# A convolution and recurrence layer on 8 cores: other engines for the batch statistics and for a cast

## The edit

The cast of the scaled tokens (the high part) moves from ScalarE to VectorE. The second norm becomes a scalar_tensor_tensor that also sums its products along the free axis. ScalarE squares the projections of both images in PSUM in one instruction, which also sums them. The two bn_stats and the bn_aggr are gone; every 14 steps a tensor_reduce adds up the sums, one tick later than the aggregate stood. After the first pass the mean comes from a product of the centered weight with the summed tokens, and the variance from the mean square less the squared mean. The projection of a step now waits for the squares of the step before, of both images at once.

```diff
...
         xs = carve(XSLOTS * 2 * TOK).rearrange("p (s i t) -> p s i t", s=XSLOTS, i=2)
         uh = carve(3 * 2 * TN // 2).bitcast(F16).rearrange("p (k i t) -> p k i t", k=3, i=2)
         ul = carve(3 * 2 * TN // 2).bitcast(F16).rearrange("p (k i t) -> p k i t", k=3, i=2)
-        zstat = carve(AGG * TPI * 2 * 6).rearrange("p (n k) -> p n k", k=6)
-        zturn = carve(TURNS * 3).rearrange("p (n k) -> p n k", k=3)
+        zpart = carve(2 * 2 * AGG * TPI).rearrange("p (b k n) -> p b k n", b=2, k=2)
+        zturn = carve(2 * TURNS).rearrange("p (k n) -> p k n", k=2)
         x1sq = carve(2 * 2 * TN).rearrange("p (k i t) -> p k i t", k=2, i=2)
         msq = carve(3 * TN).rearrange("p (k t) -> p k t", k=3)
         var = carve(TN)
...
         banks = [both[i // 2][:, i % 2, :] for i in range(8)]
         sums, rbank, ubank, cbank, zbank = banks[0], banks[1], both[1], both[2], banks[6:8]
         rcbank, pre = banks[0:2], [banks[4:6], banks[6:8]]
+        zpair = both[3][:, :, 0:TN]
         xr = [banks[2 + h][:, 0:BT * COLS] for h in range(CHAINS)]
         est, newton, ln = rs[0:64, :], nt[0:64, :], rd[0:64, :]
 
...
                     if n >= 5:
                         act.wait_ge(s_rst[n % 2], 32 * min((n - 3) // 2, OWN_PAIRS // 2))
                     act.copy(rstd[n % 2][0:64, :], newton).then_inc(s_norm, 1)
-                t = Step(j, LAG_U)
+                t = Step(j, LAG_STATS)
                 if t.live:
 
-                    act.wait_ge(s_u, t.n + 1)
-                    at_least(act, s_z, 2 * (t.n - 2))
-                    act.copy(uh[:, t.n % 3], xs[:, t.pair % XSLOTS, :, TN * t.g:TN * (t.g + 1)]).then_inc(s_uh, 1)
+                    turn, k = t.n // (AGG * TPI), t.n % (AGG * TPI)
+                    if k == 0:
+                        at_least(act, s_agg, turn - 1)
+                    act.wait_ge(s_z, 2 * (t.n + 1))
+                    ins = act.activation(zpair, zpair, ACT.Square, accum_out=zpart[:, turn % 2, 1, k:k + 1])
+                    ins.then_inc(s_bn, 1)
 
                 if n is not None and at == 1:
 
...
                 if t.own and t.g == 0:
 
                     dve.wait_ge(s_x1st, 16 * (t.pair + 1))
+                turn, at = t.n // (AGG * TPI), t.n % (AGG * TPI)
+                if at == 0:
+                    at_least(dve, s_agg, turn - 1)
                 v = xs[:, t.pair % XSLOTS, :, TN * t.g:TN * (t.g + 1)]
-                dve.tensor_tensor(v, v, ubank[:, :, 0:TN], ALU.mult).then_inc(s_u, 1)
-
-            def batch_stats(t):
-                at = t.n % (AGG * TPI)
-
-                if at == 0:
-                    at_least(dve, s_agg, t.n // (AGG * TPI))
-                for i in range(2):
-                    dve.wait_ge(s_z, 2 * t.n + i + 1)
-                    dve.bn_stats(zstat[:, 2 * at + i, :], zbank[i][:, 0:TN]).then_inc(s_bn, 1)
-
-            def join_stats(t):
-
-                if t.n % (AGG * TPI) == AGG * TPI - 1:
-                    turn = t.n // (AGG * TPI)
-                    dve.wait_ge(s_bn, 2 * t.n + 2)
-                    dve.bn_aggr(zturn[:, turn, 1:3], zstat[:, :, :].rearrange("p n k -> p (n k)")).then_inc(s_agg, 1)
+                ins = dve.scalar_tensor_tensor(v, v, 1.0, ubank[:, :, 0:TN], ALU.mult, ALU.mult,
+                                               accum_out=zpart[:, turn % 2, 0, at:at + 1])
+                ins.then_inc(s_u, 1)
+
+            def high_part(t):
+
+                dve.wait_ge(s_u, t.n + 1)
+                at_least(dve, s_z, 2 * (t.n - 2))
+                dve.tensor_copy(uh[:, t.n % 3], xs[:, t.pair % XSLOTS, :, TN * t.g:TN * (t.g + 1)]).then_inc(s_uh, 1)
+
+            def join_stats(turn):
+
+                dve.wait_ge(s_bn, (turn + 1) * AGG * TPI)
+                dve.wait_ge(s_u, (turn + 1) * AGG * TPI)
+                dve.tensor_reduce(zturn[:, :, turn:turn + 1], zpart[:, turn % 2], mybir.AxisListType.X, ALU.add).then_inc(s_agg, 1)
 
             def tick(j):
                 if j < FILL:
...
                 norm_step(j, 2)
                 if tn.live:
                     low_part(tn)
-                if tz.live:
-                    batch_stats(tz)
-                    join_stats(tz)
+                if tu.live:
+                    high_part(tu)
+                if tz.live and tz.n % (AGG * TPI) == 0 and tz.n:
+                    join_stats(tz.n // (AGG * TPI) - 1)
                 norm_step(j, 3)
                 if tc.live:
                     add_conv(tc)
...
             def v(i):
                 return vec[:, i:i + 1]
 
+            join_stats(TURNS - 1)
             dve.wait_ge(s_agg, TURNS)
-            step(dve.bn_aggr(zmv[:, :], zturn[:, :, :].rearrange("p n k -> p (n k)")))
-            step(dve.tensor_scalar(v(0), zmv[:, 1:2], EPS_BN, None, ALU.add))
+            step(dve.tensor_reduce(zsum[:, :], zturn[:, :, :], mybir.AxisListType.X, ALU.add))
+            step(dve.tensor_scalar(zsum[:, :], zsum[:, :], 1.0 / (B * TOK), None, ALU.mult))
+            dve.sem_inc(s_bnok, 1)
+            dve.wait_ge(s_zmean, 1)
+            step(dve.tensor_copy(zmv[:, 0:1], banks[0][:, 0:1]))
+            step(dve.tensor_tensor(zmv[:, 1:2], zmv[:, 0:1], zmv[:, 0:1], ALU.mult))
+            step(dve.tensor_tensor(zmv[:, 1:2], zsum[:, 1:2], zmv[:, 1:2], ALU.subtract))
+            step(dve.tensor_scalar(v(0), zmv[:, 1:2], 0.0, EPS_BN, ALU.max, ALU.add))
             dve.sem_inc(s_passa, 1)
             dve.memset(yw[:, :, :, 0:1], 0.0).then_inc(s_yz, 1)
             dve.memset(y0, 0.0).then_inc(s_yz, 1)
...
 
             def project_z(t, i):
                 pe.wait_ge(s_ul, t.n + 1)
-                at_least(pe, s_bn, 2 * (t.n - 1) + i + 1)
+                at_least(pe, s_bn, t.n)
                 high, low = uh[:, t.n % 3, i], ul[:, t.n % 3, i]
                 for k, (w, v) in enumerate([(wc_h, high), (wc_h, low), (wc_l, high)]):
                     last = pe.matmul(zbank[i][:, 0:TN], w[:, :], v, start=(k == 0), stop=(k == 2))
...
                 spread_block(1, h)
 
 
-            pe.wait_ge(s_bnok, 2)
+            pe.wait_ge(s_bnok, 1)
+            pe.matmul(banks[0][:, 0:1], wc_t[:, :], zsum[:, 0:1], start=True, stop=True).then_inc(s_zmean, 1)
+            pe.wait_ge(s_bnok, 3)
             pe.matmul(banks[4][:, 0:128], wc_nat[:, :], w_t[:, :], start=True, stop=True).then_inc(s_bnp, 1)
-            pe.wait_ge(s_bnok, 5)
+            pe.wait_ge(s_bnok, 6)
             pe.wait_ge(s_yz, 3)
 
             def project(n, h, k):
...
```

More of the change, by code:

```diff
@@ L231, in metaformer_layer @@
         v_nat = sb("v_nat", [128, 128])
+        wc_t = sb("wc_t", [128, 128])
         v_t = sb("v_t", [128, 128])
@@ L247, in metaformer_layer @@
         vec = sb("vec", [128, 16])
+        zsum = sb("zsum", [128, 2])
         zmv = sb("zmv", [128, 2])
@@ L292, in metaformer_layer @@
         s_z = sem("z_ready")
-        s_bn = sem("z_stats_ready")
+        s_bn = sem("z_squares_summed")
+        s_zmean = sem("z_mean_product")
         s_agg = sem("turn_stats_ready")
@@ L644, in _ @@
                 tick(j)
-            act.wait_ge(s_bnv, 2)
+            act.wait_ge(s_bnv, 6)
             act.activation(vec[:, 1:2], vec[:, 0:1], ACT.Sqrt).then_inc(s_bsd, 1)
             act.preload_act_table_set("sigmoid_and_others")
-            act.wait_ge(s_bnok, 1)
+            act.wait_ge(s_bnok, 2)
             act.wait_ge(s_yz, 3)
@@ L686, in _ @@
             dve.memset(xhl[:, :, :, :, 0:1], 0.0).then_inc(s_fixed, 1)
-            dve.memset(zturn[:, :, 0:1], 1.0).then_inc(s_fixed, 1)
+            dve.memset(zturn[:, :, :], 0.0).then_inc(s_fixed, 1)
             dve.memset(epsc[0:32, :], EPS_C).then_inc(s_fixed, 1)
@@ L701, in projection_parts @@
                         dve.tensor_copy(dst[:, :], bank[:, 0:128]).then_inc(s_prepc, 1)
+                dve.tensor_copy(wc_t[:, :], banks[4][:, 0:128])
                 dve.tensor_copy(wc_h[:, :], banks[4][:, 0:128]).then_inc(s_prepc, 1)
@@ L876, in _ @@
             dve.tensor_copy(a_t[:, :], banks[4][:, 0:128]).then_inc(s_bnok, 1)
-            dve.wait_ge(s_bnok, 4)
+            dve.wait_ge(s_bnok, 5)
             dve.tensor_tensor(a_l[:, :], a_t[:, :], a_h[:, :], ALU.subtract).then_inc(s_bnok, 1)
```

## The computation

```python
def _L0_ffn_ref(x, W, V, gamma, beta):
    Wx = jnp.einsum('bti,hi->bth', x, W)
    flat = Wx.reshape(B * T, H)
    mean = jnp.mean(flat, axis=0)
    var = jnp.var(flat, axis=0)
    Wx = ((flat - mean) * jax.lax.rsqrt(var + BN_EPS) * gamma + beta).reshape(B, T, H)
    def step(yt, wx_t):
        yt = jax.nn.sigmoid(wx_t + yt @ V.T)
        return (yt, yt)
    _, ys = jax.lax.scan(step, y0, jnp.swapaxes(Wx, 0, 1))
...
# x: (128, 128, 56, 56) float32; _ln_c and _ln_t normalize over the 128 channels
x = x + _L0_conv_ref(_ln_c(x), L0_conv_W)
t = _to_tokens(x)
t = t + _L0_ffn_ref(_ln_t(t), L0_ffn_W, L0_ffn_V, L0_ffn_gamma, L0_ffn_beta)
x = _from_tokens(t, x)
```

## Where the time went without the edit

| what | value |
|---|---|
| time, median of 3 | 2639.99 us (2639.59 to 2641.34) |
| span of the profiled execution (slowest core) | 2638.1 us |
| spans of the 8 cores | 2631.4 to 2638.1 us |
| granted clock of TensorE, mean by core | 0.988 to 0.991 |
| busy from 1000 to 1500 us: TensorE, VectorE, GpSimd, ScalarE | 479.9, 471.7, 459.3, 389.3 us |
| busy over the whole span: TensorE, VectorE, GpSimd, ScalarE | 94%, 89%, 81%, 73% |

### Its profile

The page is one execution under the profiler, slowest core; times in us unless marked ns, Lnnn a source line. Parts: engine busy times, 40 slices in busy tenths (PEclk is TensorE's granted clock), DMA queues, the critical chain, the costliest instruction groups (busy, mean ns, idle before and its releaser), DMA issues. The chain is left out here.

```text
span 2638.1 us, 50547 instructions; the slowest of 8 cores (2631.4 to 2638.1 us)
## 1 busy us (share of the span) xinstructions
PE 2478.7 (94%) x18284; PEld 1036.0 (39%) x18284; DVE 2344.3 (89%) x3486; ACT 1921.0 (73%) x3408; POOL 2130.5 (81%) x1217
## 2 busy tenths in 40 slices
PE   4999999999999999999999999999999999799996
PEld 1333333333333333333333333333333333266664
DVE  4577779999999999999999999999999999889995
ACT  3666667777777777777777777777777776477774
POOL 5577769999999999999999999999999996644444
PEclk8999999999999999999999999999999999999998
DMA  8988887777777777777777777777777762445522
GB/s 200 267 232 221 222 244 203 192 192 191 190 192 189 191 190 189 191 196 196 196 196 196 195 196 190 192 186 189 192 192 191 192 185 99 154 140 197 196 100 99
DMA packets 82093, 498.61 MB, mean 189 GB/s; under 512 B 9848, under 2 KB 18092, under 8 KB 67756
## 3 DMA queue, kind: packets, MB, share of 16 engines
q1 hardware_dynamic: 81844, 495.31, 69.8%
HBM read 437.27 MB, written 51.69 MB: 185 GB/s over the span
## 5 line engine op out<-in xcount | busy, mean ns | idle before, releaser
L354 POOL TENSOR_TENSOR arena<-arena 128x896 f32<-128x896 f32 x440 | 919.9, 2091 | 265.7 <-ACT arena L609 265.6
L536 POOL TENSOR_TENSOR arena<-arena 128x896 f16<-128x896 f32 x448 | 856.1, 1911 | 28.0 <-ACT arena L627 23.1
L946 PE MATMUL banks<-arena,cw_all 64*128 64x448 f16 x7056 | 744.6, 353 | 37.7 <-DVE arena L765 32.5
L586 ACT ACTIVATE arena<-arena 128x896 f32<-128x896 f32 x448 | 426.0, 951 | 393.6 <-DVE arena L765 393.6
L765 DVE TENSOR_TENSOR arena<-arena,banks 128x896 f32<-128x896 f32 x448 | 480.3, 1072 | 60.2 <-PE banks L946 44.3
L961 PE MATMUL banks<-arena,wc_h 128*128 128x448 f16 x1792 | 487.5, 354 | 37.7 <-POOL arena L536 33.6
L782 DVE BATCH_NORM_STATS2 arena<-banks 128x6 f32<-128x448 f32 x896 | 515.2, 615 | 4.1 <-PE banks L961 4.1
L946 PEld LDWEIGHTS banks<-arena,cw_all 64*128 64x128 f16 x7056 | 320.9, 94 | 441.9 <-issue 139.6
L773 DVE TENSOR_TENSOR arena<-arena,banks 128x896 f32<-128x896 f32 x448 | 482.8, 1078 | 2.5 <-PE banks L933 0.5
L978 PE MATMUL banks<-arena,sel_pair 128*32 128x448 f32 x896 | 426.8, 559 | 34.5 <-DVE arena L354 18.3
L609 ACT ACTIVATE arena<-arena 128x896 f32<-128x896 f32 x448 | 425.4, 950 | 28.6 <-DMA arena<-x 20.9
(11 more groups left out here) (127 smaller groups left out, 2811.9 us busy)
## 6 DMA issues: line engine op xcount, KB each, us to landing
arena<-x SPq DMA_DIRECT2D x64, 1792.0 KB, 10.3
arena<-x SPq DMA_DIRECT2D x124, 784.0 KB, 18.3
arena<-x SPq DMA_DIRECT2D x64, 1344.0 KB, 15.2
arena<-x SPq DMA_DIRECT2D x132, 448.0 KB, 12.7
arena<-x SPq DMA_DIRECT2D x124, 336.0 KB, 15.2
x_dram<-arena SPq DMA_DIRECT2D x8, 3136.0 KB, 21.1
arena<-x_dram SPq DMA_DIRECT2D x4, 6272.0 KB, 23.5
out_x<-arena SPq DMA_DIRECT2D x4, 6272.0 KB, 20.1
```

The source lines that it names most:

```text
L354: eng.tensor_tensor(low, low, two_steps(k + TN, up_at(t)), ALU.add).then_inc(s_fold, 1)
L536: pool.tensor_tensor(ul[:, t.n % 3], xs[:, t.pair % XSLOTS, :, TN * t.g:TN * (t.g + 1)], uh[:, t.n % 3], ALU.subtract).then_inc(s_ul, 1)
L586: act.activation(x1sq[:, t.n % 2], xs[:, t.pair % XSLOTS, :, TN * t.g:TN * (t.g + 1)], ACT.Square).then_inc(s_sq1, 1)
L946: return pe.matmul(dst, w[half, tap, :], xhl[half, t.n % XHSLOTS, a, :, tap:tap + width], start=first, stop=last)
```

## On the chip

Slower: a run takes 4.4% more time than it did.

The changed kernel takes 2756.29 us against 2639.99 us, medians of five runs each; the ratio is 1.044, with a 95% interval of 1.0426 to 1.0454. It is slower by 116 us. (In some runs of the kernels here the cores of one die fell behind those of the other; the ratios and their intervals leave those runs out, and so do not always equal the quotient of the medians.)

A forecast was written before the change was run, and what follows sets the result against it. The prediction took GpSimd (4.40 + 0.65 us) and VectorE (4.0 plus about 1 us of waiting) to bound a step at 5.05 us against 4.76; 0.29 us over some 400 steps is 115 us, so 2755 us, range 2650 to 2850.

The forecast's parts named there:

- The sign and the time: Whole kernel: slower, chance 0.80, at 2755 us, because VectorE's cast and GpSimd wait for each other in each step.
- The cast by itself: New 128x896 cast from SBUF on VectorE: an estimated 0.65 us alone, with a fixed part of about 0.15 us.
- The mean wait: VectorE's cast in each first-pass step: waits for the end of GpSimd's L354 or L536, about 1 us in the mean.
- The forecast's rival: VectorE's casts fall into gaps between GpSimd's instructions, nobody waits, steps of 4.55 us give about 2550 us; chance of faster 0.16.
- GpSimd's sum: GpSimd in each first-pass step: 4.40 us plus the cast's 0.65, as GpSimd waits for the cast, is 5.05 us.
- its own terms: VectorE's own work a step: 4.5 us, less two bn_stats of 1.15, plus cast 0.65 and accumulator read about 0.1; claimed about 4.0.
- its 0.29 us: First-pass step: growth from 4.76 to 5.05 us, 0.29 us a step.
- some 400 steps: First-pass steps with GpSimd's large addition L354 in them, over which the loss comes to 115 us.
- The 2 us for the mean's product: Between the passes: some 2 us on top for the mean's product.
- TensorE's 4.55 us: First-pass step if VectorE's lighter work were all that changed: it would fall from 4.76 us towards TensorE's 4.55 us.

The follow-up runs named there:

- the harmless cast: The changed kernel with VectorE's plain fp16 cast replaced by a tensor_scalar that also writes out its accumulator, same place and waits; ratio 1.0002 to the kernel before.

## Review

### Why the prediction was right, and where a term was off

The main cause of the 116 us is that VectorE's plain cast between two SBUF tiles and GpSimd's instructions exclude each other. With that cast alone replaced by a tensor_scalar that also writes its accumulator, at the same place and behind the same waits, the kernel took 1.0002 times the time of the kernel before (0.9956 to 1.0048), although this form is busy 1.15 us and the plain one 0.61 us when nobody is in its way. A plain cast of 16 elements a step, added to the kernel before, cost 411 us; in the other form it cost 49 us.

- The sign and the time. The forecast was 2755 us, because the cast would wait for GpSimd in each step and GpSimd for the cast. Measured: 2756.29 us. The evidence before the change was one tensor_scalar from SBUF, which ended 0.24 us after GpSimd's running instruction; its kind is the cast's kind. The Trainium skill, page "SBUF — State Buffer", section "Who interferes with whom", names copy, cast and tensor_scalar as able to enter the modes that take the pair of ports shared with GpSimd, and excepts the tensor_scalar that also writes out its accumulator. The trace agrees on both: 604 to 3703 ns for the plain cast, 1064 to 1086 ns for the other form. That the time was met within 2 us is partly luck, as the next points show.
- The cast by itself was put at 0.65 us; its shortest took 0.604 us.
- The mean wait was put at about 1 us; the steady stretch shows 1.554 - 0.61 = 0.94 us. The picture behind it was too even: a cast was to wait for the end of one running instruction in each step. In fact 42 of 98 casts wait for nothing, 42 outlast one instruction of GpSimd, and 14, one in seven, outlast two in a row, 3.7 us in all. The mean came out near by luck. The forecast's rival, casts that fall into gaps between GpSimd's instructions, is true of nearly half of them.
- GpSimd's sum missed. It was to grow by the whole cast, from 4.40 to 5.05 us of work a step, and so to set the pace together with VectorE. It grew to 453.1/98 = 4.62 us and kept about 0.5 us of idle time. When a cast finally runs, the GpSimd instruction behind it shows only 0.38 us more (1.51 against 1.13 us), and that does not happen in each step.
- VectorE comes nearest to setting the pace. With 104 to 105 steps before, its busy time went from 471.7/104.5 = 4.51 to 473.0/98 = 4.83 us a step, 0.31 us more, and the step grew by about as much; its idle time stayed at 0.27 to 0.28 us a step. The convolution on TensorE waits 42 us in 500 for it, where it waited 8. Without its waiting VectorE is busy 4.83 - 0.94 = 3.9 us; the forecast had about 4.0, though its own terms (4.5 less 1.15, plus 0.65 and 0.1) add up to 4.1.
- The step came out as 500/98 = 5.10 us against a forecast of 5.05, and 500/105 = 4.76 before. The forecast multiplied its 0.29 us by some 400 steps, those in which GpSimd also has its large addition. That holds: beside that addition, in some 420 steps, the time from the first to the last grew by 117.7 us, 0.28 a step, and in the steps behind it by 0.1 us in all.
- The 2 us for the mean's product between the passes do not show: from the start of GpSimd's last subtraction to the end it was 341.6 us before and 341.4 us after. The sum 2640 + 115 had left them out as well.
- What the change took off VectorE, bn_stats of 1.15 us a step for a cast of 0.61, was never seen by itself. With the harmless cast, which is as long as the bn_stats, VectorE is busy 464 us of 500 instead of 472, and the pace is still 104 steps in 500 us; TensorE is busy 479 of them and GpSimd 457. With the cast back on ScalarE VectorE is busy only 380, but ScalarE 464, and the kernel took 2683 us. So no run shows whether the step would fall towards TensorE's 4.55 us, as the forecast had it for casts that wait for nobody.
- ScalarE's square of both images in one instruction costs 904 ns and a read of the accumulator of 185 ns, where the cast that it gave up cost 929 ns. It delayed nobody by an amount that shows: with the harmless cast it is still there, and the time is that of the kernel before.

### What to carry to other kernels

Before moving a copy, a cast or a tensor_scalar from SBUF to SBUF onto VectorE, look at how busy GpSimd is. Here GpSimd was busy 92% of the time in the steady stretch, and even 16 elements cost 411 us over 448 steps, so the element count is not the price. Where GpSimd had only one large instruction a step, at the end of the pass, the waits cost nothing. The profile books such a wait as busy time, with no idle time before it. So look in the trace for instructions of one shape whose shortest and longest times lie far apart (here 604 and 3703 ns), and see what the neighbour does in that time. If such a cast must stay on VectorE, a form with a steady 1.07 us, and 0.08 us for its accumulator read, can be better than one that takes 0.61 us at its best: here it took the whole loss away.

### What the runs showed of the hardware

VectorE's waiting cast does not always get its turn when GpSimd's running instruction ends. It stood behind two instructions (3.69 us) in 14 of 98 steps of the changed kernel, and behind three (4.40 us for 16 elements) once in seven steps of the kernel with the tiny cast, while GpSimd ran on without a gap. In 42 of the 98 it got in after one. Wherever it waited, it ended a fixed time after a GpSimd instruction: 0.48 or 0.49 us for 128x896 elements, 0.03 or 0.04 us for 128x16. A GpSimd stream without gaps can thus hold VectorE much longer than its own longest instruction, which is 2.1 us in the mean here. What decides when the cast gets in was not tested.
